# Softmax order, single copies of turned probabilities, and a decay product through a whole group, in a fused attention and scan kernel

## The diff under test

In iterations before the scan has begun (`early`), the fourth softmax of a sample is taken one slot earlier, and ScalarE copies v just ahead of its exponentials, before the work of `inner`. In all iterations the four copies of turned probabilities are made singly, two in slot 11 and two in slot 12 (one on VectorE and one on ScalarE in each); ScalarE does attention before `inner` within a slot; and TensorE turns the next sample's normalised x in slot 14 instead of 15. The decay product now runs on through the 8 blocks of a group, so the state is no longer rescaled at each block, only set to zero at each new group, and the ring's entries are numbered accordingly.

```diff
         def entry(j, s):
-            return (j * (BT + 1) + s + 1) % RING
+            return (j * BT + s + j // GB + 1) % RING
+        def quads_read(j, s):
+            place = j * BT + s + j // GB - RING
+            if place < 0:
+                return 0
+            g, step = divmod(place, BT * GB + 1)
+            return (BT * GB * g + min(step, BT * GB - 1)) // 4 + 1
# gpsimd, attention
-                if s in (6, 7, 8, 10):
-                    nm = (6, 7, 8, 10).index(s)
+                at = (6, 7, 8, 9) if early(n + L_ATT) else (6, 7, 8, 10)
+                if s in at:
+                    nm = at.index(s)
# scalar
+            def v_copy(n):
+                if n:
+                    act.wait_ge(*filled("pv", n - 1))
+                kept("v", n, v_tok[:], bank["pa"][:])
-                if s == (8 if early(n + L_ATT) else 7):
-                    if n:
-                        act.wait_ge(*filled("pv", n - 1))
-                    kept("v", n, v_tok[:], bank["pa"][:])
-                if s in (5, 6, 7, 9):
-                    nm = (5, 6, 7, 9).index(s)
+                if s == 7 and not early(n + L_ATT):
+                    v_copy(n)
+                for nm in {5: (0,), 6: (1,), 7: (2, 3)}.get(s, ()) if early(n + L_ATT) else {5: (0,), 6: (1,), 7: (2,), 9: (3,)}.get(s, ()):
                     j = SOFTMAX[nm]
+                    if nm == 3 and early(n + L_ATT):
+                        v_copy(n)
-                if s == 12:
-                    for j in (3, 1):
-                        kept(f"p{j}", n, flat(prob_t[:, j]), bank[f"ps{j}"][:])
+                if s in (11, 12):
+                    j = 3 if s == 11 else 1
+                    kept(f"p{j}", n, flat(prob_t[:, j]), bank[f"ps{j}"][:])
# scalar, order of the stages in a slot
+                    if active(i, L_ATT):
+                        attention(s, i - L_ATT)
                     if active(i, L_INN):
                         inner(s, i - L_INN)
-                    if active(i, L_ATT):
-                        attention(s, i - L_ATT)
# vector, scan
-                if s == 0 and j:
-                    dve.wait_ge(s_h, BT * j)
-                    k = j % GB
-                    if k:
-                        nc.vector.tensor_scalar(ring[:, entry(j, -1), :], ring[:, entry(j - 1, BT - 1), :],
-                                                cum[par ^ 1][:, BT - 1:BT], cf[par][:, 2, 0:1], ALU.mult, ALU.mult).then_inc(s_keep, 1)
-                    else:
-                        nc.vector.memset(ring[:, entry(j, -1), :], 0.0).then_inc(s_keep, 1)
-                    dve.wait_ge(s_keep, j)
+                if s == 0 and j and j % GB == 0:
+                    dve.wait_ge(s_y, quads_read(j, -1))
+                    nc.vector.memset(ring[:, entry(j, -1), :], 0.0).then_inc(s_keep, 1)
+                    dve.wait_ge(s_keep, j // GB)
-                if s >= RING:
-                    dve.wait_ge(s_y, QUADS * j + (s - RING) // 4 + 1)
-                elif j and s < RING - 1:
-                    dve.wait_ge(s_y, QUADS * (j - 1) + (BT + s + 1 - RING) // 4 + 1)
+                if quads_read(j, s):
+                    dve.wait_ge(s_y, quads_read(j, s))
# vector, derived
+                    if e % GB:
+                        nc.vector.tensor_tensor_scan(out=cum[par][:], data0=cf[par][:, 2, :], data1=ones16[:],
+                                                     initial=cum[par ^ 1][:, BT - 1:BT], op0=ALU.mult, op1=ALU.mult).then_inc(s_cum, 1)
+                    else:
...
# vector, attention: the reciprocal of the sums at slots (6, 7, 8, 9) early, as on gpsimd; and
-                if s == 12:
-                    for j in (2, 0):
-                        dve.wait_ge(*filled(f"p{j}", n))
-                        nc.vector.tensor_copy(flat(prob_t[:, j]), bank[f"ps{j}"][:]).then_inc(free[f"ps{j}"], 1)
+                if s in (11, 12):
+                    j = 2 if s == 11 else 0
+                    dve.wait_ge(*filled(f"p{j}", n))
+                    nc.vector.tensor_copy(flat(prob_t[:, j]), bank[f"ps{j}"][:]).then_inc(free[f"ps{j}"], 1)
# tensor, layer_norm
-                if s == 15:
+                if s == 14:
                     pe.wait_ge(s_xn, n + 1)
                     transposes("xnT", n, lambda j: x_tok[:, P * j:P * j + P])
```

More of the change, by code:

```diff
@@ L644, in derived @@
                     dve.wait_ge(s_cf[par], 16 * (e // 2 + 1))
-                    nc.vector.memset(cum[par][:, 0:1], 1.0)
-                    nc.vector.tensor_tensor_scan(out=cum[par][:, 1:BT], data0=cf[par][:, 2, 1:BT], data1=ones16[:, 1:BT],
-                                                 initial=1.0, op0=ALU.mult, op1=ALU.mult).then_inc(s_cum, 1)
+                    if e % GB:
+                        nc.vector.tensor_tensor_scan(out=cum[par][:], data0=cf[par][:, 2, :], data1=ones16[:],
+                                                     initial=cum[par ^ 1][:, BT - 1:BT], op0=ALU.mult, op1=ALU.mult).then_inc(s_cum, 1)
+                    else:
+                        nc.vector.memset(cum[par][:, 0:1], 1.0)
+                        nc.vector.tensor_tensor_scan(out=cum[par][:, 1:BT], data0=cf[par][:, 2, 1:BT], data1=ones16[:, 1:BT],
+                                                     initial=1.0, op0=ALU.mult, op1=ALU.mult).then_inc(s_cum, 1)
                     dve.wait_ge(s_cum, e + 1)
@@ L671, in attention @@
                                                 negate=True).then_inc(s_mx, 1)
-                if s in (6, 7, 8, 10):
-                    j = SOFTMAX[(6, 7, 8, 10).index(s)]
+                at = (6, 7, 8, 9) if early(n + L_ATT) else (6, 7, 8, 10)
+                if s in at:
+                    j = SOFTMAX[at.index(s)]
                     dve.wait_ge(*emptied(f"s{j}", n))
```

## The computation

```python
# x (32,128,512) f32, cond (32,1024) f32; 16 heads of 32
def attention(x, wq, wk, wv, ww, wu, styles):
    s1, s2 = styles[:, :512], styles[:, 512:]
    x = layernorm(x * s1)
    q, k = x @ wq.T * q_dc, x @ wk.T * k_dc        # *_dc: factor by sample and channel
    v = x @ wv.T * v_dc * s2
    out = heads(softmax(q k / sqrt(32)) v) @ ww.T * w_dc
    return out + v @ wu.T * u_dc
def inner(x, t_emb, ...):
    xr, gate = split(x @ W_in.T)                    # 1024 channels each
    xn = layernorm(silu(causal_conv4(xr + t_emb) + b_conv)) * ln_g + ln_b
    Bm, Cm, dt = split(xn @ W_xproj.T)              # 16 states
    Ad = 1 - tanh(dt @ W_dt.T + b_dt) * 0.01 * tanh(A_log)
    Bd = Bm * minimum(norm(xn), 1)
    for t in range(128):
        h = clip(h * Ad[t] + Bd[t] * xn[t], -10, 10)
        y[t] = Cm[t] @ h
    return (y + D * xn) * silu(gate) @ W_out.T
x = x + attention(x, ..., cond)
out = x + inner(x, cond, ...)
```

## Baseline

| what | value |
|---|---|
| measured, median of 3 | 2145.52 us (2142.11 to 2145.95) |
| the profiled execution | 2142.95 us, span 2141.2 us |
| busy: PE, DVE, ACT, POOL | 1879.6, 1673.1, 1165.8, 566.6 us |
| 150 to 420 us (no scan yet), PE waits for ACT v_tok | 27.7 us in 6 waits, longest 4.6 |
| same stretch, PE waits for DVE prob_t | 9.8 us in 6 waits |
| same stretch, PE waits for ACT xn_t | 3.5 us in 6 waits |
| 1000 to 1400 us (all stages), PE busy, DVE busy | 385.80, 349.07 us |
| same stretch, PE waits for DVE prob_t | 11.6 us in 7 waits |
| 1860 to 2000 us (scan and output only), PE, DVE, DMA | 99.17 us, 101.66 us, 0.97 of the DMA engines |

### One profiled run, no edit

One profiled execution on the slowest core, in us unless ns is written; L12 is line 12 of the kernel. 1 busy time (PEld: TensorE's weight loads), 2 busy tenths in 40 slices (PEclk: granted clock), 3 DMA queues, 4 the chain that ended last, 5 costly groups with the idle time before them and its releaser, 6 DMA issues.

```text
span 2141.2 us, 37910 instructions
## 1 busy us (share of the span) xinstructions
PE 1879.6 (88%) x14340; PEld 1284.2 (60%) x14340; DVE 1673.1 (78%) x2843; ACT 1165.8 (54%) x2448; POOL 566.6 (26%) x486
## 2 busy tenths in 40 slices
PE   5888888799999999999999999999999976776676
PEld 4786778676667666666666666666666642222222
DVE  3556655689888888889988888888888887777774
ACT  4334333466655556666666655555666654555543
POOL 1122121223333232223233333333223222122121
PEclk9999999999999999999999999999999997888888
DMA  7020011167677766667776767676676778999995
GB/s 281 21 60 32 31 48 44 43 182 197 186 196 198 195 183 186 185 193 203 190 196 185 196 189 198 196 189 188 184 187 192 196 194 226 248 243 232 239 239 143
DMA packets 128165, 370.08 MB, mean 173 GB/s; under 512 B 27360, under 2 KB 28384, under 8 KB 127088
## 3 DMA queue, kind: packets, MB, share of 16 engines
q1 hardware_dynamic: 127984, 367.66, 62.8%
HBM read 333.26 MB, written 34.34 MB: 172 GB/s over the span
## 4 chain that ended last, share of the span: by engine, by line
PE 54%; issue 18%; DVE 14%; ACT 8%; POOL 3%; DMA 2%; SPq 0%; POOLq 0%; DVEq 0%; ACTq 0%
PE pi L841 18%; PE pa L841 10%; PE pa L972 8%; DVE ring L638 5%; PE pa L848 5%; PE ps L834 5%; DVE xc L713 4%; PE py L945 4%; ACT xc L495 2%; ACT prob L476 2%; PE ps L866 2%; PE ps L889 2%; DVE x_t L682 1%; PE ps L921 1%; POOL zb L400 1%
## 5 line engine op out<-in xcount | busy, mean ns | idle before, releaser
L638 DVE CUSTOM_DVE_ANT_0 ring<-ring,xb,top 128x1024 f32<-128x1024 f32 x512 | 734.4, 1434 | 53.7 <-ACT xb L451 42.7
L451 ACT ACTIVATE xb<-xb,bq 128x1024 f32<-128x1024 f32 x512 | 583.8, 1145 | 210.2 <-DMA xb<-xn_d 207.9
L945 PE MATMUL py<-ring,c_bd 128*32 128x512 f32 x2048 | 277.6, 664 | 126.6 <-DVE ring L638 126.5
L367 POOL TENSOR_TENSOR prob<-prob,rinv 128x512 f32<-128x512 f32 x128 | 134.1, 1050 | 587.8 <-DVE rinv L675 587.8
L713 DVE SCALAR_TENSOR_TENSOR xc<-xr,cvec,xc 128x128 f32<-128x128 f32 x768 | 261.7, 409 | 0.6 <-ACT xc L495 0.5
L841 PEld LDWEIGHTS pi<-xn_t,w 128*128 128x128 f32 x2048 | 244.5, 198 | 13.5 <-issue 10.3
L841 PE MATMUL pi<-xn_t,w 128*128 128x128 f32 x2048 | 247.3, 281 | 2.6 <-DVE x_t L698 2.6
L972 PE MATMUL pa<-w_out,z_t 128*128 128x512 f32 x512 | 239.4, 614 | 0.3 <-ACT z_t L455 0.3
L945 PEld LDWEIGHTS py<-ring,c_bd 128*32 128x32 f32 x2048 | 57.6, 115 | 266.4 <-issue 174.6
L476 ACT ACTIVATE prob<-ps,nmax 128x128 f32<-128x128 f32 x512 | 177.3, 356 | 6.4 <-DVE nmax L670 6.4
L972 PEld LDWEIGHTS pa<-w_out,z_t 128*128 128x128 f32 x512 | 95.4, 195 | 122.4 <-issue 122.4
(11 more groups left out here) (131 smaller groups left out, 2680.8 us busy)
## 6 DMA issues: line engine op xcount, KB each, us to landing
xb<-xn_d SPq DMA_DIRECT2D x512, 512.0 KB, 5.0
xn_d<-xn_tok SPq DMA_DIRECT2D x128, 128.0 KB
zb<-xn_d SPq DMA_DIRECT2D x32, 512.0 KB, 5.1
x_tok<-in_x SPq DMA_DIRECT2D x32, 256.0 KB, 2.7
s_res<-in_cond SPq DMA_DIRECT2D x32, 256.0 KB, 3.4
s_res<-in_x_t SPq DMA_DIRECT2D x32, 256.0 KB, 6.7
x_d<-thg SPq DMA_DIRECT2D x128, 64.0 KB
x_o<-x_d SPq DMA_DIRECT2D x32, 256.0 KB, 4.5
```

The costliest lines, as they stand in the source:

```text
L367: nc.gpsimd.tensor_tensor(prob[:, j], prob[:, j], rinv[:, 4 * j:4 * j + 4, None].to_broadcast([P, 4, T]), ALU.mult).then_inc(s_pr, 1)
L451: nc.scalar.activation(xb[buf][:], xb[buf][:], ACT.Copy, scale=bq[e % 2][:, s:s + 1]).then_inc(s_u, 1)
L638: nc.vector._custom_dve(bass.dve_ops.TENSOR_ADD_SAT, out=ring[:, entry(j, s), :], in0=ring[:, entry(j, s - 1), :], in1=xb[step % XBUF][:], ...
L945: last = nc.tensor.matmul(py[32 * col:32 * col + 32, H * half:H * half + H], c_bd[j % 2][:, s, :], ring[:, entry(j, s), H * half:H * half ...
```

## On the chip

The kernel now needs 0.6% less time.

The changed kernel takes 2130.27 us (median of 8, 2122.75 to 2135.92) where the kernel before takes 2142.18 us: the ratio is 0.994, 95% interval 0.9923 to 0.9958. The profiled execution took 2135.04 us, its span is 2133.2 us. So the profiled execution is one of the slower of its eight. The eight runs spread over 13 us, those of the kernel before over 5 us (2141.38 to 2146.29); 22 other runs of the kernel before, taken beside the first five experiments, spread over 11.7 us (2140.06 to 2151.72).

The account below looks back on a forecast made before the run. TensorE, stopping at hand-overs from ScalarE and VectorE, was taken to bound the early and joint stretches, and rows behind transfers the tail. 2145.5 - 9 - 10 - 1 = 2125.5 us; predicted 2126 us, range 2108 to 2143.

Parts of the forecast that it names:

- three terms: Predicted gains summed over the kernel: 9 us early, 10 us joint, 1 us tail.
- The early stretch: Attention alone: earlier prob copy and hidden xn_t copy save about 1.0 us, times 9 is 9 us.
- the tail: Last ten iterations: scan waits for rows behind transfers, so less VectorE work gains 1 us in all.
- the joint stretch: Attention and scan together: split prob copies gain about 0.5 us, times 21 is 10 us.
- The single copies: Joint stretch: turns of xc start after the first copy, head products wait for the second; about 0.5 us per iteration.
- The rescale in the joint stretch: Joint stretch: removing 0.80 us of VectorE counts as nothing, since TensorE sets the pace there.
- The rescale in the tail: Tail: scan steps wait up to 2.19 us for rows, so removing 0.80 us ten times gains 1 us.
- The feared way to the slower side: Early stretch: later tanh starts the u product 1 us later, nine times, giving 2154 us; slower overall had chance 0.07.

Follow-up runs that it names:

- the first five experiments: First five follow-up variants, measured beside the kernel before, which took 2145.78 us there; the first, the running product alone on the kernel before, took 2138.55 us.

## Looking back

### Why the prediction was right, and where it was wrong

The forecast was 2126 us (2108 to 2143), faster. The measured 2130.27 us lies in the range and on the forecast side. The forecast gain was 20 us, the measured one 11.9 us (8.0 us between the two profiled executions), and that the number came this near is in part luck: it is the sum of three terms, and two of them were far off in opposite directions. The early stretch (up to the eleventh scores product, the product with which a sample's attention begins) was to gain 9 us and lost 10.5; the tail (behind the last scores product) was to gain 1 us and gained 8.6; the joint stretch between them was to gain 10 us and gained 9.95. So 19.5 us of error on one side met 7.6 us on the other. The sum also started from 2145.5 us, where eight runs of the kernel before have a median of 2142.18. Its 42.9 us for an early iteration are one of the longest; they took 41.6 to 43.0 us, but no term rests on that.

**The main cause of the gain** is the decay product that runs through the group and so takes the rescale of the state off VectorE: alone it brings 2138.55 us against 2145.78 us (ratio 0.9967), and its trace shows the gain after attention has ended (460.6 us from the last scores product to the end instead of 467.2). The second part is the single copies of turned probabilities, which shorten a joint iteration from 58.05 to 57.65 us; with the copies back in pairs the iterations take 58.05 us again. What these copies are worth in the whole kernel is less sure: with pairs it took 2134.03 us (ratio 0.9945, against 0.994 of the changed kernel), as its early stretch came out shorter. Against both stands the new order of the early softmax, which costs more than 10 us (below).

**The single copies: right in the mechanism.** The prediction said that the turns (transposes) of xc would start after the first copy and the head products would then wait for the second, whose end hardly moves. The trace has just that: the wait of 1.66 us ahead of the turns is gone and one of 1.24 us ahead of the head products has come. The difference, 0.4 us, is what an iteration gained; 0.5 was predicted. That the whole stretch still gained the forecast 10 us is chance: 20 of its iterations gained 7.6 us together, and 2.35 us come from its first, behind an iteration that had got 3.2 us longer.

**The rescale in the joint stretch: right.** It was counted as nothing while TensorE sets the pace, and with the running product alone the iterations stay at 58.05 us.

**The rescale in the tail: wrong.** The step was that a scan step waits for its row anyway (up to 2.19 us), so that taking 0.80 us from VectorE is worth little. That wait is true of steps in the middle of a block. The rescale, however, stood at the head of a block, and the step after it waited for no row: in the trace before, VectorE's add into x_o, the rescale (0.81 us) and the step followed each other with 0.04 us or less between them. That is so at six of the nine rescales of the tail; at the last the step started 0.10 us after it, and the first two stand in the same way behind another VectorE operation. The nine take 7.2 us in all (the prediction counted ten), and the seven traced kernels without them took 458.6 to 462.2 us there, 5.0 to 8.6 us less than the 467.2 us before.

**The early stretch: wrong.** The prediction saw rightly that in nearly all iterations the u product (the one that takes the scaled turned v) would start where it had, because VectorE's product with the moved tanh stands ahead of the scaled turned v: in one iteration 11.14 us after the v product, 11.20 before. It also saw rightly that the single copy and the earlier turn of xn would save about 1.0 us (the rest of the iteration went from 26.7 to about 25.5 us). The step that failed is that the u product takes as long as before. In seven iterations it took 3.86 to 5.29 us before, 4.46 on average, and 5.33 to 6.52 us after, 6.02 on average, since TensorE now stopped twice (2.56 us, then 2.1 to 3.3 us) and its granted clock was at the lower level, 1.2 of 2.4 GHz, for most of that product: 0.56 in its window, and 0.90 over the stretch from 100 to 440 us instead of 0.95. With three added products in each of the two stops the clock stayed at 1.00, the u product took 3.84 us, and the kernel took 2119.82 us. The Trainium skill, in TensorE: Matmul & The Clock Gate, section "HAM oscillation — how this bites in real kernels", describes a TensorE that falls back to half clock at every round because it waits between bursts of work; the traces here agree, with 0.50 right after a stop.

**What the early order costs.** With it put back as before and all else changed, the kernel took 2117.45 us, 0.986 of the kernel before measured beside it, where the changed kernel has 0.994: 13 us by the medians, about 17 by the ratios. Its early stretch took 447.5 us, against 456.5 before and 467.0 in the changed kernel. So the copies and the earlier turn did bring the 9 us that were forecast, and the new order took 19.5 us away; that the whole kernel shows less fits the other two stretches, 5 us longer in that trace than in the changed kernel's. That cost has two shares in an iteration. At full clock in both, an iteration takes 40.5 us with the new order and 39.2 us with the old, since the u product starts 1.3 us later (11.14 and 9.82 us after the v product). The clock costs 2.1 us per iteration in the new order (42.6 on average against 40.5) and 1.5 us in the old (40.7 against 39.2), about 0.5 us more in the new.

**The feared way to the slower side** was a u product that starts 1 us later in nine iterations, because the tanh comes later. It came in one iteration, the one from the second to the third scores product: there VectorE waited 3.62 us for the tanh (0.61 us before), the u product started 2.5 us later, and the iteration took 40.19 us instead of 37.08. In the others VectorE's wait for the tanh grew too, from 1.9 to 3.7 us, but the u product started where it had, or 0.1 to 0.5 us later by the timeline, and ran longer.

**What stays open.** The iteration in which the scan begins takes 46.72 us after and 43.50 us before; 2.6 of these 3.2 us are its u product (6.47 and 3.86 us). With the old early order it takes 44.79 us, of which the u product explains 0.8 of the 1.3 us; for the other 0.5 us there is a new wait of 1.14 us for VectorE late in the iteration, and no kernel was measured that tells which part of the change brings it. The earlier turn of xn and ScalarE's new order of attention and inner work were not measured alone either. Nor is it shown why, with the copies in pairs, some iterations kept the full clock behind the same two stops.

### What to carry to other kernels

Where an engine's order is changed to release one operation early, follow the operations it is put ahead of to their own readers: here the copy of v came 2.1 us earlier, the tanh behind it 1.9 us later, and at full clock the next product started 1.3 us later for it. When TensorE stops more than once in an iteration, price the products behind each stop at the lower clock too, and look at the granted clock in windows around them; a variant with added products that just fit into the stops tells what the clock is worth. Products that overrun the stops do not: five in each stop kept the clock at 1.00 as well, but the kernel took 2144.2 us. An operation that sits at a place where an engine has its row ready counts in full, even in a stretch where most steps wait for transfers.

### What the hardware showed that was not expected

Added work made the kernel faster: 10.5 us less by three discarded products in each of two stops of the early iterations, since it kept the granted clock at 1.00 (0.90 without). In the changed kernel iterations of about 42.1 and 43.3 us take turns, with u products of about 5.4 and 6.5 us; no run here shows what makes them alternate. The changed kernel's eight runs spread over 13 us, those of the kernel before over 5 us in the same round and over 11.7 us in 22 further runs, so the spread can't be put down to the change; only one execution of each kernel was profiled.
